# Filler transposes on TensorE at the start, and two reorderings around a pair's rows, in a fused attention and mixture-of-experts kernel

### What does this kernel compute?

```python
def reference(x, ctx, cond, length, W_a, W_c, w12, w3, gate_w):
    # _layernorm: (v - mean) / sqrt(var + 1e-5)
    h = _layernorm(x)                                       # (16, 256, 256)
    score = einsum('nqh,hk,nlk->nql', h, W_a, ctx)          # ctx (16, 120, 256)
    align = softmax(where(mask(cond, length), -1e9, score), axis=2)
    align = align * exp(-(l - cond) ** 2 / 128)
    context = einsum('nql,nlh->nqh', align, ctx)
    x = x + tanh(concatenate([context, h], axis=2) @ W_c.T)

    h = _layernorm(x)
    top_s, top_i = top_k(einsum('btd,ed->bte', h, gate_w), 2)
    p = sum(one_hot(top_i, 8) * softmax(top_s)[..., None], axis=-2)
    h12 = einsum('btd,ehd->bteh', h, w12)                   # w12 (8, 1024, 256)
    hidden = silu(h12[..., :512]) * h12[..., 512:]
    return x + sum(p[..., None] * einsum('bteh,edh->bted', hidden, w3), axis=-2)
```

### What does the change do?

Three edits. TensorE transposes the identity into a PSUM tile that nothing reads at that point: ten times ahead of the first batch's rows, three times behind them, twice behind the first keys. On VectorE, `rest_of_x(6)` comes ahead of the last three parts of the slot table. At the passage from pairs to singles, the first waiting single's rows (`round_x(33)` on ScalarE, `rest_of_x(33)` on VectorE) come ahead of the last pair's second half of hidden values. The wait for the constants (`s_cst`) now stands ahead of the ten transposes too.

```diff
@@ ScalarE, pairs
                 silu(j, 1)
                 if j < PAIRS - 1:
                     stage_high(j + 1, 1)
+                else:
+                    round_x(j + 2)
                 round_hidden(j, 1)
-            round_x(PAIRS + 1)
             for j in range(PAIRS, SLOTS):
@@ VectorE, fifth pair
             first_half(5)
             slot_experts()
             normalise(7)
+            rest_of_x(6)
             rows_skipped()
             expert_columns()
             row_column()
-            rest_of_x(6)
             keep_meta(6)
             second_part(5)
@@ VectorE, last pair
             gated(PAIRS - 1, 1)
+            rest_of_x(PAIRS + 1)
             rest_of_hidden(PAIRS - 1, 1)
-            rest_of_x(PAIRS + 1)
             keep_meta(PAIRS + 1)
@@ TensorE
+            def keep_busy(times):
+                for i in range(times):
+                    pe.transpose(psR[:, 0:P], ident[:, :], ident[:, :])
+
             def step(s):
...
                 if here(n):
                     if s == -1:
+                        pe.wait_ge(s_cst, 4)
+                        keep_busy(10)
                         turn_rows(0)
+                        keep_busy(3)
                         pe.wait_ge(s_wac, 3)
...
                 if s == -1:
+                    keep_busy(2)
                     pe.wait_ge(s_wc, 16)
```

### Where does the old version spend its time?

The page is one execution under the profiler, slowest core; times in us unless marked ns, Lnnn a source line. Parts: engine busy times, 40 slices in busy tenths (PEclk is TensorE's granted clock), DMA queues, the critical chain, the costliest instruction groups (busy, mean ns, idle before and its releaser), DMA issues.

```text
span 466.4 us, 11091 instructions
## 1 busy us (share of the span) xinstructions
PE 450.3 (97%) x3500; PEld 432.4 (93%) x3500; DVE 345.9 (74%) x922; ACT 280.6 (60%) x529; POOL 213.5 (46%) x184
## 2 busy tenths in 40 slices
PE   5999999999999998999999999999999999999994
PEld 5898999999899998999999999999999999998883
DVE  5898787778888888676777677677767767766871
ACT  2556556556676656665666666566666656666771
POOL 3122676678657486524333422432342244255842
PEclk9999999999999999999999999999999999999998
DMA  7786778986343485523523442353244234223413
GB/s 237 251 278 168 277 251 290 311 292 202 107 138 103 69 246 130 103 48 50 91 39 58 74 68 48 51 88 51 48 72 71 48 51 80 36 37 61 56 22 36
DMA packets 39688, 55.21 MB, mean 118 GB/s; under 512 B 4432, under 2 KB 35280, under 8 KB 38608
## 3 DMA queue, kind: packets, MB, share of 16 engines
q1 hardware_dynamic: 25776, 35.49, 24.6%
q0 software_dynamic: 13296, 18.23, 23.1%
q10 hardware_dynamic: 560, 0.79, 0.5%
HBM read 29.44 MB, written 25.05 MB: 117 GB/s over the span
## 4 chain that ended last, share of the span: by engine, by line
PE 88%; DVE 7%; DMA 1%; ACT 1%; issue 1%; POOLq 0%; SPq 0%; ACTq 0%; DVEq 0%
PE psY L1687 19%; PE psHa L1664 19%; PE psHb L1664 19%; PE psO L1557 5%; PE psO L1581 3%; PE psX L1647 3%; PE psSE L1524 2%; PE psR L1609 2%; PE psKV L1536 2%; PE psKV L1563 2%; PE psHb L1701 2%; PE psHa L1701 2%; PE psY L1750 2%; DMA leni<-length 1%; PE psX2T L1599 1%
## 5 line engine op out<-in xcount | busy, mean ns | idle before, releaser
L598 POOL DMA_INDIRECT out_rows<-yb,meta x71 | 115.6, 1628 | 174.8 <-ACT yb L762 135.7
L1110 DVE TENSOR_TENSOR stage<-w,stage 128x1024 fp32r<-128x1024 f32 x70 | 85.7, 1225 | 31.7 <-ACT stage L734 31.3
L1664 PE MATMUL psHb<-xt,stage 128*128 128x256 f32 x768 | 99.7, 286 | 0.4 <-ACT th L713 0.4
L1664 PE MATMUL psHa<-xt,stage 128*128 128x256 f32 x768 | 97.7, 283 | 1.0 <-DVE xt L1100 1.0
L1687 PE MATMUL psY<-w,ht 128*128 x768 | 97.8, 283 | 0.7 <-DVE ht L1120 0.4
L1664 PEld LDWEIGHTS psHa<-xt,stage 128*128 128x128 f32 x768 | 94.4, 192 | 1.2 <-DVE xt L1100 1.2
L1687 PEld LDWEIGHTS psY<-w,ht 128*128 128x128 f32 x768 | 94.5, 192 | 1.1 <-issue 1.1
L1664 PEld LDWEIGHTS psHb<-xt,stage 128*128 128x128 f32 x768 | 93.9, 191 | 0.5 <-issue 0.5
L571 POOL DMA_INDIRECT expert_rows<-x,idx x64 | 65.1, 1017 | 37.1 <-DVE idx L996 21.4
L734 ACT ACTIVATE stage<-w 128x1024 fp32r x70 | 74.0, 1059 | 6.9 <-issue 2.9
L1116 DVE TENSOR_TENSOR sil<-sil,psHb 128x512 f32<-128x512 f32 x32 | 22.0, 687 | 43.1 <-ACT sil L749 43.1
(11 more groups left out here) (204 smaller groups left out, 634.6 us busy)
## 6 DMA issues: line engine op xcount, KB each, us to landing
xb<-expert_rows SPq DMA_DIRECT2D x32, 272.0 KB, 3.5
w<-w_experts SPq DMA_DIRECT2D x8, 1024.0 KB, 7.6
w<-w_experts SPq DMA_DIRECT2D x8, 512.0 KB, 5.4
out_rows<-x SPq DMA_DIRECT2D x16, 256.0 KB, 3.1
x<-x_in SPq DMA_DIRECT2D x15, 256.0 KB, 4.2
expert_rows<-tail SPq DMA_DIRECT2D x9, 272.0 KB, 3.4
cx<-context SPq DMA_DIRECT2D x16, 120.0 KB, 4.0
out_rows<-yb,meta POOLq DMA_INDIRECT x71, 4.2
```

Of the source, the lines that this page charges most:

```text
L598: pool.indirect_dma_start(out_d, bass.IndirectOffsetOnAxis(ap=meta[:, k % MR, h, NE:NE + 1].bitcast(I32), axis=0), yb[:, k % 2, h, :], Non ...
L1110: dve.tensor_tensor(staged(j, h)[:, 1, :, :], w12[:, ds(e, 1), :, h * PAIR:(h + 1) * PAIR].rearrange("p a b c -> p (a b) c"), staged(j, h) ...
L1664: mm = pe.matmul(psH[h][:, m, side, :], stage[h][:, wpart, 2 * c + side, m * P:(m + 1) * P], xt2[:, j % 2, xpart, c, :], start=n == 0, sto ...
```

### How fast was the old version?

| | before |
|---|---|
| time, median of 3 runs | 468.6 us (468.21 to 468.77) |
| profiled execution: its time, its span | 468.26 us, 466.4 us |
| TensorE (PE) matmul busy | 450.3 us (97%), 3500 instructions |
| VectorE (DVE) busy | 345.9 us (74%), 922 |
| ScalarE (ACT) busy | 280.6 us (60%), 529 |
| GpSimd (POOL) busy | 213.5 us (46%), 184 |
| chain of work that ended last | PE 88%, DVE 7%, DMA 1%, ACT 1%, issue 1% |

### What happened to the run time?

Faster: a run takes 0.57% less time than it did.

| | before | after |
|---|---|---|
| time, median | 468.58 us (468.11 to 468.77, 6 runs) | 465.87 us (465.61 to 466.27, 6 runs) |
| ratio after to before, 95% interval | | 0.9943 (0.9932 to 0.9954) |
| profiled execution: its time, its span | 468.26 us, 466.4 us | 465.7 us, 463.8 us |
| TensorE matmul busy | 450.3 us, 3500 instructions | 451.5 us, 3515 instructions |

TensorE is busy for longer than before (the 15 fillers) in a shorter span, so the gain did not come out of its work.

What follows compares the result with a forecast made beforehand. TensorE was taken to bound the kernel, its matmuls busy for 97% of the span. The likeliest case summed 0 + 1.0 + 0.24, about 1.2 us, to 467.4 us, range 466.7 to 468.7 us.

Steps and rivals of the forecast that it cites:

- the start: First matmuls: fillers bring TensorE's faster rate perhaps 1 to 1.5 us sooner, but VectorE sets the end; counted 0.
- a wait behind the slot table: Hidden product waiting 1.0 us for VectorE's remaining rows: nearly all goes if at the sixth pair (6 in 10), otherwise nothing.
- a wait at the passage to the singles: TensorE's 0.24 us wait for the remaining part ending at 423.31 us goes; no other sizeable wait before the last singles.
- The slower case that the prediction named: Start: five fillers behind the first rows cost 1.4 us without sooner speed; with the 1.0 us wait kept, 469.6 us.

### Why the prediction fell short

The main cause of the gain is the two reorderings. With both of them and no fillers the kernel took 466.20 us where the kernel before took 468.36 us on the same chip; the whole change took 465.99 us there. The prediction had the direction and the places right, and sized two terms of its sum too small: it forecast 0 us for the start, 1.0 us for a wait behind the slot table and 0.24 us for a wait at the passage to the singles. In the profiles TensorE's last group of matmuls starts 2.54 us sooner, 1.30 us more than this sum; 0.69 us of these stand at the passage, 0.14 us at the table, 0.20 us at the start and 0.27 us elsewhere.

**The passage to the singles: the step that failed most.** The prediction took the 0.24 us that TensorE was listed as idle before it turned a single's rows as the whole price of that wait. The edit gave 0.93 us: the stretch from the first single's hidden product to the last pair's output went from 3.92 to 2.99 us, and with this edit alone the kernel took 467.64 us instead of 468.59 us. Three parts make it up.

- The listed 0.24 us.
- Neighbouring groups of matmuls overlap when nothing holds them: in the kernel after, the product that starts at 418.74 us and lasts 3.02 us is listed to 421.76 us, while the next group starts at 421.59 us, 0.17 us sooner. A wait destroys this overlap too, and the idle time does not contain it. So this start came 0.24 + 0.16 = 0.40 us later than it could (420.20 to 423.45 us, 3.25 us, against 2.85 us after). The Trainium skill states that the end that a trace gives for a TensorE instruction is estimated from its size (Perfetto Trace Analysis, Tensor Engine Instruction). The trace agrees in so far as a listed end lies 0.17 us behind the next group's start; starts are what to subtract.
- From these transposes to the last pair's output it took 0.67 us before and 0.14 us after, 0.53 us more. In the profile it is an idle 0.26 us put down to "issue", which the prediction did not count (it saw no other wait of size there). Most of it was a consequence of the wait: the load of the output's table entry into a register stood behind the waiting transposes. With that one load moved ahead of them, and the wait left in place, the idle time was gone, the stretch fell to 0.40 us and the kernel took 468.18 us instead of 468.59 us. Of the other 0.26 us about 0.20 us are a lead that was lost: undisturbed, the weight load of these transposes starts 0.23 us ahead of their matmuls (421.36 and 421.59 us), behind the wait 0.03 us (423.42 and 423.45 us). The rest is not explained; the address instructions that still stand behind the transposes are a candidate that was not tried.

The starts of the weight loads alone give the same sum: from the single's hidden product to the output 3.94 us before and 2.99 us after, 0.95 us, of which 0.60 us came until the transposes and 0.35 us behind them, 0.27 us of the latter by the register load.

**The slot table: right, and a little short.** The prediction gave 6 in 10 that the 1.0 us wait stood at the sixth pair. It did, in the trace at 184.38 us, right behind the table work; the totals that the prediction went by could not tell this. The edit gave 1.10 to 1.14 us between the starts of two hidden products, again the idle 1.04 us and the lost overlap. With it alone the kernel took 467.01 us instead of 468.59 us; the profile explains 1.1 us of these 1.6 us, and the rest is open. The table work did move into time that cost nothing, as forecast.

**The start: zero in the execution that was read; what the fillers give elsewhere stays open.** The prediction argued that VectorE's masks, which begin when the lengths land, set the end, so that a faster TensorE only waits longer. In the profile it read that holds: the wait grew from 0.2 to 0.5 us. The 0.20 us by which the first outputs moved is no proof for the fillers, as VectorE's corrected weights start anywhere from 12.14 to 12.41 us in five profiles without them and from 12.08 to 12.32 us in three with them.

What the argument missed is that one profile is one draw. TensorE stood only 0.2 us ahead of VectorE in it, and without the fillers the moment at which TensorE gets faster differs between executions. In one profile without them the matmuls were still slow past 10 us (1.65 us for a group that took 1.10 us elsewhere) and the first outputs started at 13.85 us and not at 13.02 us, waiting for nothing. With the fillers no such start was seen, but they do not always bring TensorE forward: it reached the next batch's rows at 11.75, 12.33 and 12.44 us in three profiles with them, and at 12.21 us in the kernel before.

The timed runs give the fillers a small gain. Added alone to the kernel before they gave 0.66 us (0.23 to 1.1). On top of both reorderings the mean of five runs fell by 0.46 us, which is not clear of noise: 465.71 to 467.43 us without them, 465.72 to 466.23 us with them. It fits that the fillers cut off late starts, but this is inferred from one profile and the spread, and there is a rival. The end of the kernel varies too: from the start of TensorE's last group to the end of the span the eight profiles take 7.35 to 8.47 us, as each add of rows to the output waits for the adds of earlier slots. The profile with the late start lost 0.83 us at the start and 0.69 us at the end against the kernel before. A longer run of another kernel, 467.55 us with the table's edit alone, had its first outputs at 13.10 us and lost 1.0 us at the end.

The slower case that the prediction named, five fillers at 0.27 us each with no sooner speed, did not occur: the first keys, behind the fillers, took 1.33 us in the profile of the whole change and 1.87 and 1.90 us in two others with fillers, against 2.06 us without.

### What carries over to other kernels?

Price a wait of TensorE by the distance between two starts, with the wait and in an undisturbed repeat of the same work, and not by its idle time: here a listed 0.24 us cost 0.93 us. Look at what stands behind the waiting instruction in the engine's list: here a register load behind it cost 0.27 us. And where two engines arrive within a few tenths of a microsecond of each other, ask which of them wanders from run to run; a single profile cannot say that. Before a difference between runs is put down to one end of the kernel, look at the other: here the stretch behind the last matmuls varied by 1.1 us.

### What did the runs show of the hardware that was not expected?

- Without fillers TensorE's step from the slow to the fast rate came during the group of matmuls that starts near 7.6 us (1.17, 1.73 and 1.89 us in three profiles) or right behind it (1.93 us, with the next group at 0.60 us, in one), and past 10 us in a fifth; with fillers ahead of the first rows it came within or behind the first keys (1.33 to 1.90 us instead of 2.06 us), before 8.5 us in all three. The Trainium skill says that the point of this step differs from run to run (TensorE: Matmul & The Clock Gate, What you observe); the traces agree that it differs, and by more than the 0.5 us either way that the page gives: in one the fast rate was there by 8.82 us, in another not yet at 10.08 us.
- The granted clock does not show this step: it reads 1.00, the 2.4 GHz level, from 0 to 14 us, while four transposes take 1.09 us at 4.76 us and 0.60 us at 12.21 us. The windows of the profile with the late step (only the passage's edit), with stretch, length, busy time of PE, PEld, DVE, ACT and POOL, clock, DMA share and GB/s:

```profile
4.85:8.00 3.15, 3.15 (x13) 2.89 (x14) 1.93 (x7) 0.70 (x2) 0.95 (x3) 1.00 0.35 108
8.00:11.50 3.50, 3.50 (x12) 2.90 (x12) 3.12 (x9) 0.48 (x2) 1.60 (x15) 1.00 1.10 384
11.50:14.00 2.50, 2.50 (x23) 2.47 (x22) 2.43 (x10) 1.01 (x4) 0.00 (x0) 1.00 0.98 361
```

  TensorE is busy all through, and the clock column (the 1.00 ahead of the DMA share) is the same ahead of the step and behind it. Durations of equal instructions tell the rate; this column did not.
- One register load held behind a waiting instruction cost 0.27 us between the starts of two groups of matmuls (0.67 us against 0.40 us).
- The stretch behind TensorE's last matmuls is not constant: 7.35 us to 8.47 us from the start of their last group to the end of the span, in eight profiles. In the three over 8 us the last store of output rows waited for the one before and started 3.71 to 3.94 us behind that group's start; in the other five it started 3.08 to 3.15 us behind it.
